# Ranks of listed edges read by one-hot products from an SBUF table, and the row added to all of x kept in PSUM

**Profiler page.** The page is one execution under the profiler, slowest core; times in us unless marked ns, Lnnn a source line. Parts: engine busy times, 40 slices in busy tenths (PEclk is TensorE's granted clock), DMA queues, the critical chain, the costliest instruction groups (busy, mean ns, idle before and its releaser), DMA issues.

```text
span 1739.1 us, 11850 instructions
## 1 busy us (share of the span) xinstructions
PE 575.8 (33%) x2388; PEld 301.4 (17%) x2388; DVE 1088.5 (63%) x3131; ACT 173.9 (10%) x362; POOL 1275.3 (73%) x1238
## 2 busy tenths in 40 slices
PE   0108870026766543480000040720000002665660
PEld 0002220012222342130000020310000001443440
DVE  7779984339999999894003885583311039878700
ACT  0000000000000131000000240520000001222210
POOL 6777775777777777777777767777777762777775
PEclk9999985555555555555555565865555555555555
DMA  1223446511111000200002203212000020100000
GB/s 39 86 73 111 160 165 211 184 20 20 20 20 19 13 14 14 97 4 4 7 2 83 86 10 110 63 38 68 24 16 12 11 102 18 32 23 22 11 13 9
DMA packets 55382, 88.49 MB, mean 51 GB/s; under 512 B 26672, under 2 KB 46296, under 8 KB 51337
## 3 DMA queue, kind: packets, MB, share of 16 engines
q0 software_dynamic: 39152, 19.23, 6.9%
q1 hardware_dynamic: 9694, 42.43, 6.4%
q10 hardware_dynamic: 6458, 26.03, 4.3%
HBM read 43.25 MB, written 45.33 MB: 51 GB/s over the span
## 4 chain that ended last, share of the span: by engine, by line
POOL 47%; DVE 26%; issue 18%; PE 4%; DMA 2%; POOLq 1%; ACT 1%; DVEq 0%; SPq 0%
POOL buf_ab L970 12%; POOL x_src L970 9%; POOL rows L970 7%; POOL out_x L976 6%; POOL h_table L976 5%; DVE x_ring L1630 5%; DVE wide_c L1635 5%; POOL key_b L970 3%; POOL key_t L970 3%; DVE buf_ab L1704 2%; POOL level_table L976 2%; DVE buf_ab L1696 2%; DVE x_src L2000 1%; PE ps_o L2473 1%; PE ps_o L2471 1%
## 5 line engine op out<-in xcount | busy, mean ns | idle before, releaser
L976 POOL DMA_INDIRECT out_x<-rows,tail_index x196 | 199.5, 1018 | 98.3 <-issue 59.0
L970 POOL DMA_INDIRECT buf_ab<-in_x,dst_raw x196 | 214.9, 1097 | 69.6 <-issue 69.6
L970 POOL DMA_INDIRECT rows<-edge_rows,row_index x196 | 199.6, 1018 | 73.3 <-issue 59.4
L970 POOL DMA_INDIRECT x_src<-in_x,src_index x196 | 200.2, 1022 | 59.7 <-issue 59.4
L2403 PE MATMUL ps_u<-bond_rows,w_t 32*128 32x512 f32 x392 | 150.5, 1132 | 107.4 <-DVE x_ring L1630 103.3
L1630 DVE TENSOR_TENSOR x_ring<-ps_u,rows 128x1024 f32<-128x1024 f32 x98 | 115.4, 1219 | 5.8 <-PE ps_u L2403 2.0
L970 POOL DMA_INDIRECT x_src<-x_table,key_i x90 | 94.1, 1045 | 33.0 <-issue 27.1
L976 POOL DMA_INDIRECT h_table<-x_src,hot x90 | 89.3, 992 | 36.4 <-issue 27.1
L1635 DVE TENSOR_REDUCE wide_c<-x_ring 128x64 f32<-128x1024 f32 x98 | 114.4, 1208 | 0.0
L2494 PE MATMUL ps_o<-hot 128*128 128x391 f16 x392 | 99.2, 374 | 20.4 <-DVE hot L1342 17.8
L1340 DVE TENSOR_SCALAR hot<-lo_iota,src_lo 128x782 f16<-128x782 f16 x196 | 86.7, 442 | 1.0 <-DVE x_ring L1355 0.2
(11 more groups left out here) (468 smaller groups left out, 1662.2 us busy)
## 6 DMA issues: line engine op xcount, KB each, us to landing
x_ring<-in_x ACTq DMA_DIRECT2D x6, 1136.0 KB, 5.4
out_x<-x_ring ACTq DMA_DIRECT2D x6, 1136.0 KB, 5.1
y_table<-x_ring SPq DMA_DIRECT2D x8, 784.0 KB, 8.9
buf_ab<-h_table SPq DMA_DIRECT2D x4, 1568.0 KB, 8.2
buf_ab<-in_x ACTq DMA_DIRECT2D x5, 1136.0 KB
out_x<-buf_ab ACTq DMA_DIRECT2D x5, 1136.0 KB, 4.3
edge_rows<-buf_ab SPq DMA_DIRECT2D x7, 700.0 KB, 3.5
buf_ab<-in_x,dst_raw POOLq DMA_INDIRECT x196, 3.4
```

Of the source, the lines that this page charges most:

```text
L970: gp.indirect_dma_start(out=to, out_offset=None, in_=table, in_offset=bass.IndirectOffsetOnAxis(ap=rows_at, axis=0), bounds_check=table.sh ...
L976: gp.indirect_dma_start(out=table, in_=of, in_offset=None, out_offset=bass.IndirectOffsetOnAxis(ap=rows_at, axis=0), bounds_check=table.sh ...
```

**Starting point.**

- median of 3 runs: 1747.49 us (1746.54 to 1747.95)
- the profiled execution, its own time: 1740.88 us
- its span: 1739.1 us, mean granted TensorE clock 0.586
- GpSimd (POOL) busy: 1275.3 us, 73% of the span, 1238 instructions
- VectorE (DVE) busy: 1088.5 us, 63%, 3131 instructions
- TensorE (PE) busy: 575.8 us, 33%
- ScalarE (ACT) busy: 173.9 us, 10%
- chain that ended last: POOL 47%, DVE 26%, issue 18%, PE 4%, DMA 2%

**Reference program.**

```python
h = relu(layernorm(x)); x = x + L0(h, edge_attr_16, edge_index_t)     # one 32x32 matrix per edge, times h[dst], summed by src
h = relu(layernorm(x)); x = x + L1(h, ..., edge_index)                # edge MLP with batch norm over pairs of nodes
h = relu(layernorm(x)); x = x + L2(h, src, dst, 3)                    # three rounds of weighted sums
h = relu(layernorm(x)); x = x + L3(h, edge_index, ...)                # edge softmax, then relu(h @ W1 + b1) @ W2 + b2
...
# L2
X = emb
for _ in range(3):
    X = segment_sum(edge_weight[:, None] * X[col], row)
...
# L3, for a node without edges: h = 0, so it adds the same row to every such node
h = relu(h @ W1 + b1) @ W2 + b2
```

**Patch.** The ranks are no longer stored to `rank_table` and gathered. VectorE splits each rank word into two float16 halves (`rank_map`, 128 by 196 words in SBUF); in `count_level2` it splits each slot into partition and place and reads the rank by the same look-up as `which_are_live`, now a function with its groups as an argument: 45 columns in 12 groups of up to four, 196 words wide. GpSimd's last two chunks of `sources` follow each other directly. The constant row of L3 stays in PSUM (`ps_idle`), from which `add_idle` reads it, and all 12 pieces now stand in the loop of `hot`, one every 16 columns.

```diff
+    IDLE_EVERY = TILES // (XCH + 1)
     MAPS = TILES // MAP
     assert MAPS * MAP == TILES
+    MAP_GROUPS = [range(MAP * g, MAP * g + MAP) for g in range(MAPS)]
+    RANK_GROUPS = [range(j, min(j + 4, NARROW)) for j in range(0, NARROW, 4)]
...
-        rank_table = dram("rank_table", (SLOTS, 1), I32)
...
+        rank_map = sb("rank_map", [P, 2, TILES], F16)
+        rank_at_part, rank_at_place, rank_found = (sb(n, [P, NARROW]) for n in ("rank_at_part", "rank_at_place", "rank_found"))
...
-        idle_row = sb("idle_row", [P, D])
...
+        rank_part = [x_ring[0][:, n * 4 * TILES:(n + 1) * 4 * TILES].rearrange("p (t w) -> p t w", w=TILES) for n in range(2)]
...
+        ps_idle = ps_t[1][:, 3, 0:D]
         ps_map_turn = [ps_u[0][:, n, :].bitcast(F16)[:, 0:MAP * P] for n in range(2)]
+        ps_rank_turn = [ps_t[n][:, :, :].rearrange("p a b -> p (a b)").bitcast(F16) for n in range(2)]
+        ps_ranks = [[ps_u[n][:, j // 2, TILES * (j % 2):TILES * (j % 2 + 1)] for j in range(4)] for n in range(2)]
...
-            sp.wait_ge(rank_made, 1)
-            sp.dma_start(rank_table.rearrange("(p t) k -> p (t k)", p=P), rank_words[:, :]).then_inc(rank_stored, 16)
...
-            def copy_hot():
-
-                for g in range(MAPS):
-                    act.wait_ge(hot_turned, g + 1)
+            def copy_hot(done, groups, of):
+
+                for g, cols in enumerate(groups):
+                    act.wait_ge(hot_turned, done + g + 1)
                     if g >= 2:
-                        act.wait_ge(map_read, g - 1)
-                    act.activation(map_turned[g % 2], ps_map_turn[g % 2], ACT.Copy).then_inc(hot_kept, 1)
+                        act.wait_ge(map_read, done + g - 1)
+                    width = P * len(cols)
+                    act.activation(map_turned[g % 2][:, 0:width], of[g % 2][:, 0:width], ACT.Copy).then_inc(hot_kept, 1)
...
+                            copy_hot(0, MAP_GROUPS, ps_map_turn)
                         if 0 <= q < QUADS and (n or j == QUADS_C):
                             copy_norm(q, q % 2)
                     if stage:
                         stage(n)
             normed[0] += NC
+            copy_hot(MAPS, RANK_GROUPS, ps_rank_turn)
...
-            sources([NC - 2])
-            gp.wait_ge(at_known, 1)
-            gp.wait_ge(rank_stored, 16)
-            for j in range(NARROW):
-                gather(live_last[:, j:j + 1], rank_table, live_at[:, j:j + 1], got_last)
-            sources([NC - 1])
-            gp.wait_ge(got_last, 16 * NARROW)
+            sources([NC - 2, NC - 1])
             gp.wait_ge(level2_blanked, 32)
...
-            link(v.tensor_copy(idle_row[:, :], ps_small[:, 0:D]))
 
             def add_idle(c):
                 v.wait_ge(x_loaded[c % 2], 16 * (c // 2 + 1))
                 if c < XCH:
                     ring = x_ring[c % 2][:, :].rearrange("p (r d) -> p r d", d=D)
-                    link(v.tensor_tensor(ring, ring, over_t(idle_row[:, :], XROWS), ALU.add))
+                    link(v.tensor_tensor(ring, ring, over_t(ps_idle, XROWS), ALU.add))
                 else:
                     left = x_ring[c % 2][0:XLEFT, 0:D]
-                    link(v.tensor_tensor(left, left, idle_row[0:XLEFT, :], ALU.add))
+                    link(v.tensor_tensor(left, left, ps_idle[0:XLEFT, :], ALU.add))
                 v.sem_inc(x_added, 1)
 
             for t in range(TILES):
                 hot(t, t % HOT)
-                if t % HOT_LOOP == HOT_LOOP - 1:
-                    add_idle(t // HOT_LOOP)
+                if t % IDLE_EVERY == IDLE_EVERY - 1:
+                    add_idle(t // IDLE_EVERY)
...
             v.sem_inc(map_made, 1)
-            for c in range(TILES // HOT_LOOP, XCH + 1):
-                add_idle(c)
             v.wait_ge(last_stored, 32)
...
+            def look_up(done, groups, hi, lo, found, part, to):
+
+                width = found[0][0].shape[1]
+                for g in range(len(groups) + 2):
+                    if g < len(groups):
+                        if g >= 2:
+                            v.wait_ge(hot_turned, done + g - 1)
+                        for n, at in enumerate(groups[g]):
+                            last = v.tensor_scalar(map_hot[g % 2][:, n * P:(n + 1) * P], lo_iota[:, 0:P],
+                                                   hi[:, at:at + 1], None, ALU.is_equal)
+                        last.then_inc(hot_listed, 1)
+                    if g >= 2:
+                        cols, s = groups[g - 2], g % 2
+                        v.wait_ge(map_read, done + g - 1)
+                        for n, at in enumerate(cols):
+                            step(v.scalar_tensor_tensor(part[s][:, n, :], lo_iota[:, 0:width], lo[:, at:at + 1],
+                                                        found[s][n], ALU.is_equal, ALU.mult))
+                        settle()
+                        v.sem_inc(map_taken, 1)
+                        step(v.tensor_reduce(out=to[:, cols.start:cols.stop], in_=part[s][:, 0:len(cols), :],
+                                             op=ALU.add, axis=AX.X))
+                settle()
...
+                look_up(0, MAP_GROUPS, src_hi, src_lo, [[bank[:, j, :] for j in range(MAP)] for bank in ps_map],
+                        map_part, map_word)
...
-                link(v.tensor_tensor(rank_words[:, :], rank_upto[:, :], live_upto[:, :], ALU.add))
-                v.sem_inc(rank_made, 1)
+                step(v.tensor_scalar(live_upto[:, :], live_upto[:, :], 1.0, None, ALU.is_lt))
+                settle()
+                link(v.scalar_tensor_tensor(rank_words[:, :], rank_upto[:, :], 1.0, live_upto[:, :], ALU.add, ALU.mult))
+                for half, bits in enumerate((127, 0x7fff80)):
+                    link(v.tensor_scalar(map_bit, rank_words[:, :], bits, None, ALU.bitwise_and))
+                    link(v.tensor_copy(rank_map[:, half, :], map_bit))
...
             def count_level2():
@@ -1820,8 +1822,15 @@
                 scan_groups(buf_c, buf_c, goes_on[:, :], 0.0, (ALU.mult, ALU.add))
                 v.wait_ge(got_at, 16 * NARROW)
                 link(v.tensor_copy(live_at, live_at_f))
-                v.sem_inc(at_known, 1)
-                v.wait_ge(got_last, 16 * NARROW)
+                ROUND = 12582912.0
+                link(v.tensor_scalar(rank_at_part[:, :], live_at_f, 1.0 / TILES, 0.5 / TILES - 0.5, ALU.mult, ALU.add))
+                link(v.tensor_scalar(rank_at_part[:, :], rank_at_part[:, :], ROUND, None, ALU.add))
+                link(v.tensor_scalar(rank_at_part[:, :], rank_at_part[:, :], ROUND, None, ALU.subtract))
+                link(v.scalar_tensor_tensor(rank_at_place[:, :], rank_at_part[:, :], -float(TILES), live_at_f,
+                                            ALU.mult, ALU.add))
+                look_up(MAPS, RANK_GROUPS, rank_at_part, rank_at_place, ps_ranks, rank_part, rank_found)
+                link(v.tensor_scalar(is_level2, rank_found[:, :], 0.0, float(NOWHERE + 1), ALU.is_equal, ALU.mult))
+                link(v.scalar_tensor_tensor(live_last, rank_found[:, :], -1.0, is_level2, ALU.add, ALU.add))
                 link(v.tensor_scalar(is_level2, live_last, float(NOWHERE), None, ALU.is_lt))
...
-            pe.matmul(ps_small[:, 0:D], rb3a_w[:, :], w3b_bd[0:H2, 0:D], start=True, stop=False)
-            pe.matmul(ps_small[:, 0:D], ones[0:1, :], b3b_row[:, 0:D], start=False, stop=True).then_inc(from_pe, 1)
+            pe.matmul(ps_idle, rb3a_w[:, :], w3b_bd[0:H2, 0:D], start=True, stop=False)
+            pe.matmul(ps_idle, ones[0:1, :], b3b_row[:, 0:D], start=False, stop=True).then_inc(from_pe, 1)
...
+            def look_up(done, groups, turned, found, table):
+
+                for g in range(len(groups) + 1):
+                    if g < len(groups):
+                        pe.wait_ge(hot_listed, done + g + 1)
                         if g >= 2:
-                            pe.wait_ge(hot_kept, g - 1)
-                        for j in range(MAP):
-                            cols = slice(j * P, (j + 1) * P)
-                            last = pe.transpose(ps_map_turn[g % 2][:, cols], map_hot[g % 2][:, cols], ident16[:, :])
+                            pe.wait_ge(hot_kept, done + g - 1)
+                        for n in range(len(groups[g])):
+                            cols = slice(n * P, (n + 1) * P)
+                            last = pe.transpose(turned[g % 2][:, cols], map_hot[g % 2][:, cols], ident16[:, :])
                         last.then_inc(hot_turned, 1)
                     if g:
-                        done = g - 1
-                        pe.wait_ge(hot_kept, done + 1)
-                        if done >= 2:
-                            pe.wait_ge(map_taken, done - 1)
-                        for j in range(MAP):
+                        s = (g - 1) % 2
+                        pe.wait_ge(hot_kept, done + g)
+                        if g > 2:
+                            pe.wait_ge(map_taken, done + g - 2)
```

(18 more changed lines are left out.)

**Outcome.** New time over old: 0.9523, so faster.

| | before | after |
|---|---|---|
| median of 4 runs, us | 1747.32 (1746.54 to 1747.95) | 1663.53 (1658.43 to 1669.04) |
| ratio | | 0.9523, 95% interval 0.9491 to 0.9555 |
| profiled execution, its own time | 1740.88 | 1658.55 |
| its span | 1739.1 | 1656.8 |
| GpSimd busy, instructions | 1275.3, 1238 | 1215.7, 1193 |

The median before is 1747.32 and not 1747.49 us because a fourth run (1747.14 us) was added to the three. The change takes 83.8 us off the median and 82.3 us off the profiled span. The four runs after lie at two levels: 1658.4 and 1658.6, and 1668.5 and 1669.0.

What follows compares the result with a forecast made beforehand. GpSimd's column gathers were taken to set the time. Removing the rank gathers (58.5 us) plus undisturbed early adds (14 us) gave about 72 us off 1747.5 us: 1675 us, 8 in 10 between 1667 and 1690 us.

Steps and rivals of the forecast that it cites:

- main term: GpSimd's queue before the last source gathers: removing the 45 rank gathers shortens the end by the whole 58.5 us.
- the early one: Early stage where VectorE adds the constant row: nine adds from PSUM give back about 1.5 us each, 14 us.
- The look-up costs no time at the end: VectorE's twelve look-up groups, about 3.1 us each, some 37 us (45 with the fill), fit in 94.6 us idle.
- A row read from PSUM leaves GpSimd alone: Early adds: a PSUM operand should be nearly as fast and, if GpSimd is undisturbed, give back 14 us.
- The failed step: GpSimd's queue has no gap longer than 0.3 us; the early stage gains only 14 us, from nine adds.
- The five adds moved forward: Adds placed earlier, coming about every 11 us; expected not to reach the chain.
- its two terms: 58.5 us from the removed rank gathers plus 14 us from the early PSUM adds, about 72 us.
- The other case of the prediction: Early adds: if the PSUM add still holds GpSimd up, the time is about 1688 us; no chance given.

**Why the prediction was right in its main term and wrong in the early one.**

The prediction was 1675 us with a range of 1667 to 1690 us; the change measured 1663.5 us, 83.8 us below before, where 72 us had been forecast. The main cause of the gain is the 45 rank gathers that left GpSimd's queue, 58.4 us of the 82.1 us in the traces; the rest, 24 us, is the row of L3 read from PSUM, and there the forecast was too small. Point by point:

- **The main cause is the 45 rank gathers that left GpSimd's queue.** The prediction put them at 58.5 us (45 times 996 ns busy, and 13.7 us of issue) and let all of it reach the end. Right: with the look-up alone, the row of L3 in SBUF and the adds where they had been, the kernel took 1686.1 us against 1746.1 us before, 60.1 us less. In the two traces the last source gather moved up by 82.1 us, of which 23.7 had been won before the first source gather; 58.4 us are left for the 45 gathers.

- **The look-up costs no time at the end.** It was sized at 3.1 us a group and 37 us in all, inside VectorE's idle time. Right: a group came every 3.08 us, the whole took 36.7 us, and 23.3 us of idle time remained before VectorE could use the last source gathers. With the whole look-up done twice the kernel's profiled run was 12.5 us longer, not 36.7 us (1671.0 against 1658.5 us, neither with a long gather of `node_last`).

- **A row read from PSUM leaves GpSimd alone.** The prediction expected this from the bond multiply, which reads one operand from PSUM, and gave it 14 us for nine adds. The mechanism is right, and this term was 15.4 us by the traces: the last `dst_raw` gather started at 272.1 instead of 287.5 us. The nine gathers that the adds had held up account for 14.6 us of it, and one that had started during a scan, and after the change had started 0.4 us ahead of it, for 0.8 us. After the change no gather beside an add took longer than its 1.0 us, and the add from PSUM took 2.51 us like the one from SBUF. With the row put back to SBUF and the adds left at their new places, each of the eleven large adds had a gather of 2.2 to 2.7 us beside it, and the kernel took 1684.6 us instead of 1661.1 us. The Trainium skill, page "SBUF — State Buffer", section "Who interferes with whom", says that a VectorE instruction with two SBUF inputs contends with a GpSimd instruction that reads SBUF, and one with at most one SBUF input, outside the 2-port modes, does not. These runs agree, for indirect DMAs whose indices lie in SBUF: 2.7 us against 1.0 us.

- **The failed step: the early gain was sized at 14 us and was 24.2 us.** The prediction held that GpSimd's queue ran without a gap longer than 0.3 us, and ended its sum where the gathers end. But the trace before had a gap of 13.9 us in front of the first gather of edge rows, in which GpSimd waited for the last gather to land and for the last edge rows to be stored. This wait was put at no change without a reason, and it fell to 5.3 us; from the start of the last `dst_raw` gather to that of the first gather of edge rows the time shrank by 8.8 us. The store alone went from 10.1 to 3.1 us, the landing from 4.0 to 2.4 us.

- **Why that store became shorter.** Before, the store was issued at 291.57 us, between a load of x at 291.25 and a store of x at 291.63 us, 1136 KB each. With the gathers no longer held up it starts at 274.5 us, after the last x transfer (264.5 us). With the adds back at their old places but the row in PSUM, the x transfers started at 277.8 us, the store of edge rows at 275.3 us, ahead of them, took 3.2 us, and the kernel took 1663.3 us, within the intervals the same as the changed one. With the adds moved but the row in SBUF, the store came at 293.8 us, after the x traffic, and took 3.2 us. With neither, it came at 292.7 us, into that traffic, and took 10.6 us. So either part of the edit keeps the two apart, and which of them meets is a matter of a few microseconds of order. That the transfers of x stretch the store rests on these two meetings and three misses; a kernel without x traffic was not tried.

- **The five adds moved forward do not matter.** As predicted: with the row in PSUM, the new and the old places take the same time within the intervals (1661.1 and 1663.3 us). With the row in SBUF the medians are 1.5 us apart (1684.6 against 1686.1 us), within the intervals, and the spans of the two traces 6.0 us: the shorter landing and store bring 9.0 us, and two more held gathers take 2.8 us.

- **The range.** 58.5 and 24.2 us make 82.7 us, or 1664.6 us from 1747.3; the median was 1663.5 us. That this agrees within 1.1 us is in part chance, as both kernels have runs at two levels: the two profiled runs, low ones (1740.9 and 1658.5 us), are 82.3 us apart, and the high ones (about 1747.3 and 1668.8 us) 78.5 us. By both the gain is more than the 72 us of the sum. A floor of 1667 us left only 8 us for everything beside its two terms. The other case of the prediction, a row in PSUM that holds GpSimd up as before, is 1689 us by its own terms (1747.5 less 58.5 us) and not 1688 us; it did not come.

- **The spread of the changed kernel** (about 1658 and 1668 us, four runs of eight each) has most likely a cause of its own, which the prediction did not name: VectorE's 32 back-to-back scans, both operands in SBUF, either let GpSimd's gathers through at 1.08 us each or held one of them for 9.82 us, until the scans were over. With one operand of the scans in PSUM the four runs lay within 1654.5 to 1657.7 us and no such gather took more than 1.01 us in the one trace; four runs are few for a level that comes half of the time. The profiles of all kernels agree: in the four of high runs a gather of `node_last` took 8.45 to 9.82 us, in the four of low runs none took more than 2.93 us. The kernel before had the same scans, and its profiled run, a low one, a gather of 2.93 us there. No high run of it was profiled, so that its two levels have this cause too is not shown.

**What to carry to other kernels.**

When an in-order queue sets the time, price a removed entry at its duration plus the issue behind it, and check that the replacement fits in the idle time of the engine that takes it over; both can be read ahead of the run. When a stage that ends in a transfer moves by 15 us, look at what else the DMA queues issue at the old and the new moment: here the transfer behind the stage changed by half as much again. An operand that many VectorE operations with a second SBUF operand read beside GpSimd's DMAs is worth keeping in PSUM: here it was worth 22.8 us on the medians (1686.1 against 1663.3 us, the adds at their old places in both).

**What the runs showed of the hardware that was not expected.**

- A run of 32 scans on VectorE, 14.8 us long, held up one indirect DMA of GpSimd, which took 9.82 us, in one execution and none in another of the same kernel (longest 1.25 us). A lone add of 2.51 us with both operands in SBUF held up the gather that started during it in each of the 29 cases that the three traces with such adds show, to 2.2 to 3.3 us instead of 1.0 us. A gather already under way when the add began was not held (1.0 us, 1.2 us in one case).
- A held gather ended 0.87 or 0.88 us after the add in all 29 cases, and 0.86 to 0.88 us after the last of the 32 scans in the five traces in which these held one. In the kernel before, the add ran from 148.64 to 151.15 us, and the gather that started at 148.98 us ended at 152.02 us. So what a gather loses depends on where in the add it starts.
- An f32 add of 128x2272 took 2.51 us with its second operand in SBUF and 2.51 us with it in PSUM; the bond multiply's 1218 ns for 1024 columns would have made it 2.7 us.
- A store of 700 KB took 3.1 us alone, 3.2 us with a store of 384 KB issued 0.4 us behind it, and 10.1 to 10.6 us when issued within half a microsecond of two transfers of 1136 KB on another queue.
